# A new head: order of the first loads, where the small weights are prepared, and how group 1's x is loaded

## The diff under test

The first loads change their order. SyncE's queue: the taps, the left piece of group 0's x, its right piece, B in four transfers by 32 partitions, A, the four parts of W, ffn_bias, and the left piece of group 1's x; the right piece of group 1's x is issued after the 16 moves of group 0. ScalarE's queue: cond, ctx_w, chan_bias, lora_weights. Before, SyncE's was B, x of group 0, W; ScalarE's was the taps, the rest, and x of group 1 whole.

The moves of group 0 go four channels of the first half ahead, then the halves alternate. The selection tile pick has 32 columns instead of 128 and needs one copy instead of four; toep is built on 32 partitions and repeated on the other three quarters by VectorE (one) and ScalarE (two copies). ScalarE copies cond_t and ctxw_t, which VectorE did. LoRA's weights are spread over rows by a matmul and multiply A in its permuting copies, where they multiplied B; B is turned by one VectorE transpose, where it was four multiplies, four TensorE transposes and a ScalarE copy. TensorE computes the bias and the spread of the weights ahead of the first convolution, with some idle matmuls (keep_busy) between. ct_hi of channel 0 is made ahead of the last wt_hi.

The diff at its core (declarations of tiles and semaphores and TensorE's removed lines left out, marked with ...):

```diff
+        def repeat_toep(copy, a):
+            return copy(toep[a * SQ:(a + 1) * SQ], toep[0:SQ])
...
+            sp.dma_start(taps[:], conv_w.rearrange("o c k -> o (c k)")).then_inc(taps_in, LANDED)
+            sp.dma_start(xp[:, 0:CG, PAD:PAD + SPLIT_COL], x[:, 0:CG, 0:SPLIT_COL]).then_inc(x_left_in[0], LANDED)
+            sp.dma_start(xp[:, 0:CG, PAD + SPLIT_COL:PAD + L], x[:, 0:CG, SPLIT_COL:L]).then_inc(x_right_in[0], LANDED)
+            for q in range(QUADS):
+                sp.dma_start(b_nat[q * SQ:(q + 1) * SQ].rearrange("j i k r -> j i (k r)"),
+                             lora_b[2 * q:2 * q + 2].rearrange("i (j k) r -> j i (k r)", j=SQ)).then_inc(b_in, LANDED)
+            sp.dma_start(a_nat[:], lora_a.rearrange("i r l -> (i r) l")).then_inc(a_in, LANDED)
             for t in range(MT):
                 sp.dma_start(w_nat[:, t, :], ffn_w[t * P:(t + 1) * P, :]).then_inc(w_in[t], LANDED)
-
-            def move(g, b):
+            sp.dma_start(ffn_bias_rows[:], ffn_bias.rearrange("(a m) -> a m", a=1).to_broadcast([P, M])
+                         ).then_inc(ffn_bias_in, LANDED)
+            sp.dma_start(xp[:, CG:2 * CG, PAD:PAD + SPLIT_COL], x[:, CG:2 * CG, 0:SPLIT_COL]
+                         ).then_inc(x_left_in[1], LANDED)
+
+            def move(g, b, channels):
...
-            for b in range(HALVES):
-                move(0, b)
+            AHEAD = 4
+            move(0, 0, range(AHEAD))
+            for o in range(CG):
+                move(0, 1, range(o, o + 1))
+                if o + AHEAD < CG:
+                    move(0, 0, range(o + AHEAD, o + AHEAD + 1))
+            sp.dma_start(xp[:, CG:2 * CG, PAD + SPLIT_COL:PAD + L], x[:, CG:2 * CG, SPLIT_COL:L]
+                         ).then_inc(x_right_in[1], LANDED)
             for g in range(GROUPS - 1):
                 store(g, 0)
-                move(g + 1, 0)
+                move(g + 1, 0, range(CG))
                 store(g, 2)
-                move(g + 1, 1)
+                move(g + 1, 1, range(CG))
...
-            act.dma_start(taps[:], conv_w.rearrange("o c k -> o (c k)")).then_inc(taps_in, LANDED)
-            act.dma_start(lw_rows[:], lora_weights.rearrange("(a i) -> a i", a=1).to_broadcast([P, NL])
-                          ).then_inc(lw_in, LANDED)
             act.dma_start(cond_nat[:], cond).then_inc(cond_in, LANDED)
             act.dma_start(ctxw_nat[:], ctx_w).then_inc(ctxw_in, LANDED)
-            with nc.allow_non_contiguous_dma(reason="a column of 32 numbers"):
-                act.dma_start(chan_col[:], chan_bias.rearrange("(g o) -> o g", o=CG)).then_inc(chan_in, LANDED)
-            act.dma_start(a_nat[:], lora_a.rearrange("i r l -> (i r) l")).then_inc(a_in, LANDED)
-            act.dma_start(ffn_bias_rows[:], ffn_bias.rearrange("(a m) -> a m", a=1).to_broadcast([P, M])
-                          ).then_inc(ffn_bias_in, LANDED)
+            act.dma_start(chan_nat[:], chan_bias.rearrange("(g o) -> g o", o=CG)).then_inc(chan_in, LANDED)
+            act.dma_start(lw_nat[:], lora_weights.rearrange("(i a) -> i a", a=1)).then_inc(lw_in, LANDED)
...
-            act.wait_ge(bt_ps, 1)
-            nc.scalar.mul(bt[:].rearrange("k (p t) -> k t p", t=MT),
-                          ps_y[:, 2, :].rearrange("k (t p) -> k t p", t=MT), LORA_SCALE).then_inc(bt_ready, 1)
+            act.wait_ge(cond_ps, 1)
+            nc.scalar.copy(cond_t[:], ps_y[:, 2, 0:P]).then_inc(cond_t_ready, 1)
+            act.wait_ge(ctxw_ps, 1)
+            nc.scalar.copy(
+                ctxw_t[:].rearrange("d g (r o) -> d g r o", o=CG),
+                ps_conv[:, 2, 0:C].rearrange("d (g o) -> d g o", o=CG).unsqueeze(2).to_broadcast([P, GROUPS, ROWS, CG])
+            ).then_inc(cond_t_ready, 1)
+            act.wait_ge(toep_dve, 1)
+            for a in (2, 3):
+                repeat_toep(nc.scalar.copy, a).then_inc(toep_act, 1)
+            act.wait_ge(lw_ps, 1)
+            nc.scalar.mul(lw_scaled[:], ps_conv[:, 1, 0:1], LORA_SCALE).then_inc(lw_ready, 1)
             act.wait_ge(a_in, LANDED)
+            act.wait_ge(lw_ready, 1)
             for lt in range(KT):
-                permute_l(nc.scalar.copy, a_perm[:], a_nat[:], lt).then_inc(a_perm_ready, 1)
+                permute_l(lambda slots, picked: nc.scalar.mul(slots, picked, lw_scaled[:, 0:1]), a_perm[:], a_nat[:], lt
+                          ).then_inc(a_perm_ready, 1)
...
-            load_x(1)
             for lt in range(KT):
                 act.wait_ge(weff_ps, lt + 1)
                 nc.scalar.copy(wt_hi[:, lt, :], ps_conv[:, lt, :]).then_inc(wt_hi_ready, 1)
+                if lt == KT - 2:
+                    c_hi(0, 0)
             for g in range(GROUPS):
-                for o in range(CG):
+                for o in range(1 if g == 0 else 0, CG):
...
+            nc.vector.tensor_copy(pick[:].rearrange("k d (c s) -> k d c s", s=WIN), shifted).then_inc(pick_ready, 1)
             dve.wait_ge(taps_ps, 1)
             nc.vector.tensor_copy(taps_t[:], ps_y[0:CG * TAPS, 0, 0:C]).then_inc(taps_t_ready, 1)
-            dve.wait_ge(cond_ps, 2)
-            nc.vector.tensor_copy(cond_t[:], ps_y[:, 2, 0:P]).then_inc(cond_t_ready, 1)
-            for g in range(GROUPS):
-                nc.vector.tensor_copy(
-                    ctxw_t[:, g, :].rearrange("d (r o) -> d r o", o=CG),
-                    ps_y[:, 2, P + g * CG:P + (g + 1) * CG].unsqueeze(1).to_broadcast([P, ROWS, CG])
-                ).then_inc(cond_t_ready, 1)
+            dve.wait_ge(toep_ps, 1)
+            nc.vector.tensor_copy(toep[0:SQ].rearrange("p g k (s o) -> p (k s) g o", o=CG),
+                                  ps_y[0:SQ, 1, 0:SHIFTS * C].rearrange("p (j g o) -> p j g o", g=GROUPS, o=CG)
+                                  ).then_inc(toep_dve, 1)
+            dve.wait_ge(toep_dve, 1)
+            repeat_toep(nc.vector.tensor_copy, 1).then_inc(toep_dve, 1)
...
+                if g < 2:
+                    dve.wait_ge((x_left_in if i < 2 else x_right_in)[g], LANDED)
+                elif i == 0:
+                    dve.wait_ge(x_in[g - 2], LANDED)
...
-            dve.wait_ge(b_in, LANDED)
-            dve.wait_ge(lw_in, LANDED)
-            for t in range(MT):
-                nc.vector.tensor_tensor(
-                    b_col[:, t, :].rearrange("p (i r) -> p i r", i=NL), b_nat[:, :, t, :],
-                    lw_rows[:].unsqueeze(2).to_broadcast([P, NL, RANK]), ALU.mult
-                ).then_inc(b_col_ready, 1)
-            dve.wait_ge(toep_ps, 1)
-            nc.vector.tensor_copy(toep[:].rearrange("p g k (s o) -> p (k s) g o", o=CG),
-                                  ps_y[:, 1, 0:SHIFTS * C].rearrange("p (j g o) -> p j g o", g=GROUPS, o=CG)
-                                  ).then_inc(toep_ready, 1)
+            dve.wait_ge(chan_in, LANDED)
+            nc.vector.tensor_copy(chan_wide[:].rearrange("g (r o) -> g r o", o=CG),
+                                  chan_nat[:].unsqueeze(1).to_broadcast([GROUPS, ROWS, CG])).then_inc(chan_wide_ready, 1)
...
+            dve.wait_ge(b_in, LANDED * QUADS)
+            nc.vector.transpose(bt[:].rearrange("k (j m) -> k m j", j=SQ),
+                                b_nat[:].rearrange("j i k r -> j k i r")).then_inc(bt_ready, 1)
...
+            def keep_busy(times):
+                for _ in range(times):
+                    nc.tensor.matmul(ps_conv[:, 0, 0:P], ident[:], ident[:], start=True, stop=True)
+
             pe.wait_ge(ident_ready, 1)
-            for _ in range(WARM_UP):
-                nc.tensor.matmul(ps_y[:, 0, 0:P], ident[:], ident[:], start=True, stop=True)
+            keep_busy(WARM_UP)
             pe.wait_ge(taps_in, LANDED)
             nc.tensor.transpose(ps_y[0:CG * TAPS, 0, 0:C], taps[:], ident[0:C, 0:C]).then_inc(taps_ps, 1)
             pe.wait_ge(cond_in, LANDED)
             nc.tensor.transpose(ps_y[:, 2, 0:P], cond_nat[:], ident[:]).then_inc(cond_ps, 1)
-            pe.wait_ge(ctxw_in, LANDED)
-            nc.tensor.transpose(ps_y[:, 2, P:P + C], ctxw_nat[:], ident[0:C, 0:C]).then_inc(cond_ps, 1)
             pe.wait_ge(taps_t_ready, 1)
-            pe.wait_ge(pick_ready, QUADS)
+            pe.wait_ge(pick_ready, 1)
             for k in range(REACH):
                 for s in range(WIN):
                     j = k * WIN + s
-                    mm = nc.tensor.matmul(ps_y[:, 1, j * C:(j + 1) * C], pick[:, k * WIN - s + WIN - 1, :], taps_t[:],
+                    mm = nc.tensor.matmul(ps_y[0:SQ, 1, j * C:(j + 1) * C], pick[:, k * WIN - s + WIN - 1, :], taps_t[:],
                                           start=True, stop=True)
             mm.then_inc(toep_ps, 1)
-            pe.wait_ge(cond_t_ready, 1 + GROUPS)
-            pe.wait_ge(b_col_ready, MT)
-            for t in range(MT):
-                mm = nc.tensor.transpose(ps_y[:, 2, t * P:(t + 1) * P], b_col[:, t, :], ident[:])
-            mm.then_inc(bt_ps, 1)
-            pe.wait_ge(spread_ready, 1)
-            pe.wait_ge(chan_in, LANDED)
```

(98 more changed lines are left out.)

## What the kernel has to compute

```python
# grouped convolution over positions: 32 channels in 4 groups of 8, 9 taps, padding 4
c = conv_general_dilated(x, weight, window_strides=(1,), padding=[(4, 4)], feature_group_count=4)
ctx = einsum('nd,od->no', cond, c_weight)
c = c + ctx[:, :, None] + chan_bias[None, :, None]
# feed-forward over positions, with eight LoRA pairs of rank 16
h = einsum('bsd,nrd->nbsr', c, lora_A)
lora_out = einsum('nbsr,nor->bso', h, lora_B * (2.0 * lora_weights)[:, None, None])
out = x + einsum('bsd,od->bso', c, W) + ffn_bias + lora_out
```

## Baseline

| what | value |
|---|---|
| median of 3 runs | 149.22 us (148.75 to 149.57) |
| the profiled execution | 149.29 us, span of its records 147.5 us |
| PE busy | 136.1 us, 92% of the span |
| PEld busy | 100.3 us, 68% |
| POOL busy | 81.7 us, 55% |
| DVE busy | 68.0 us, 46% |
| ACT busy | 27.3 us, 19% |
| granted TensorE clock | 1.00 |
| DMA | 27.30 MB, mean 185 GB/s |

### Profiler output for the unedited kernel

How to read it: one execution, slowest core, us unless ns; L and a number is a source line. 1 busy time by engine, 2 the same in 40 slices (tenths; PEclk the granted TensorE clock), 3 DMA queues, 4 the chain that set the end, 5 groups by cost and what they waited for, 6 DMA issues and landing times.

```text
span 147.5 us, 2985 instructions
## 1 busy us (share of the span) xinstructions
PE 136.1 (92%) x1253; PEld 100.3 (68%) x1253; DVE 68.0 (46%) x106; ACT 27.3 (19%) x51; POOL 81.7 (55%) x63
## 2 busy tenths in 40 slices
PE   5059999896999999999999999999999999999992
PEld 5049845375874856888748568886584788888892
DVE  5031876535493815335936163179351721321321
ACT  0300650028600000242300003810000058000000
POOL 2001514002999999995999702996994039930000
DMA  5899195578496086499951685843028479232143
GB/s 99 249 377 352 27 359 202 143 172 208 111 399 255 10 206 218 119 297 299 373 198 39 152 245 133 248 190 142 4 70 203 161 182 292 95 142 94 53 159 126
DMA packets 17174, 27.30 MB, mean 185 GB/s; under 512 B 2792, under 2 KB 5256, under 8 KB 17160
## 3 DMA queue, kind: packets, MB, share of 16 engines
q1 hardware_dynamic: 13328, 20.19, 45.5%
q10 hardware_dynamic: 3832, 6.91, 13.7%
HBM read 10.32 MB, written 8.39 MB: 127 GB/s over the span
## 4 chain that ended last, share of the span: by engine, by line
PE 91%; DMA 5%; issue 2%; ACTq 1%; DVE 0%
PE ps_y L431 60%; PE ps_conv L419 16%; DMA cond_nat<-in_cond_dram 5%; PE ps_y L456 4%; PE ps_y L419 3%; PE ps_conv L483 2%; PE ps_conv L488 2%; PE ps_y L469 1%; PE ps_y L462 1%; ACTq L253 0%; PE ps_y L466 0%; PE ps_y L448 0%; ACTq L252 0%; DVE xp L404 0%; PE ps_y L450 0%
## 5 line engine op out<-in xcount | busy, mean ns | idle before, releaser
L229 POOL TENSOR_TENSOR ct_lo<-ct,ct_hi 128x512 fp32r<-128x512 f32 x32 | 40.4, 1292 | 29.6 <-ACT ct_hi L270 29.6
L224 POOL TENSOR_TENSOR xp<-xp,ffn_bias_rows 128x1024 f32<-128x1024 f32 x16 | 37.9, 2394 | 5.9 <-DVE xt L328 5.9
L349 DVE TENSOR_TENSOR xp<-ps_y,xp 128x512 f32<-128x512 f32 x31 | 21.2, 684 | 42.0 <-PE ps_y L431 42.0
L431 PE MATMUL ps_y<-wt_hi,ct_hi 128*128 128x512 f32 (+1 forms) x132 | 35.4, 390 | 1.2 <-issue 1.2
L431 PE MATMUL ps_y<-wt_lo,ct_hi 128*128 128x512 f32 (+1 forms) x132 | 34.6, 383 | 0.0
L431 PE MATMUL ps_y<-wt_hi,ct_lo 128*128 128x512 f32 (+1 forms) x132 | 34.5, 383 | 0.0
L270 ACT CAST ct_hi<-ct 128x512 fp32r<-128x512 f32 x32 | 19.0, 621 | 70.9 <-DMA ct<-conv 70.4
L431 PEld LDWEIGHTS ps_y<-wt_hi,ct_hi 128*128 128x128 f32 x132 | 23.9, 188 | 11.0 <-issue 6.4
L431 PEld LDWEIGHTS ps_y<-wt_lo,ct_hi 128*128 128x128 f32 x132 | 24.4, 188 | 5.0
L431 PEld LDWEIGHTS ps_y<-wt_hi,ct_lo 128*128 128x128 f32 x132 | 24.4, 188 | 5.0
L338 DVE TENSOR_TENSOR conv<-ps_conv,conv_bias 128x512 f32<-128x512 f32 x28 | 17.4, 684 | 16.6 <-PE ps_conv L419 16.6
(11 more groups left out here) (43 smaller groups left out, 41.1 us busy)
## 6 DMA issues: line engine op xcount, KB each, us to landing
ct<-conv SPq DMA_DIRECT2D x64, 128.0 KB, 2.5
out_dram<-xp SPq DMA_DIRECT2D x15, 512.0 KB, 3.4
xp<-in_x_dram ACTq DMA_DIRECT2D x3, 2048.0 KB, 7.8
xp<-in_x_dram SPq DMA_DIRECT2D x1, 1040.0 KB, 8.0
w_nat<-in_L_ffn_W_dram SPq DMA_DIRECT2D x4, 256.0 KB, 9.5
xp<-in_x_dram SPq DMA_DIRECT2D x1, 1008.0 KB, 11.5
b_nat<-in_L_ffn_lora_B_dram SPq DMA_DIRECT2D x1, 256.0 KB, 2.9
a_nat<-in_L_ffn_lora_A_dram ACTq DMA_DIRECT2D x1, 256.0 KB, 6.8
```

What stands on the lines that cost most here:

```text
L224: nc.gpsimd.tensor_tensor(part, part, ffn_bias_rows[:].unsqueeze(1).to_broadcast([P, 2, M]), ALU.add).then_inc(xres_ready, 1)
L229: nc.gpsimd.tensor_tensor(ct_lo[:, o, :], ct[:, o, :], ct_hi[:, o, :].bitcast(F32), ALU.subtract).then_inc(lo_ready, 1)
L349: nc.vector.tensor_tensor(row, ps_y[:, n % QUADS, :], row, ALU.add).then_inc(y_ready, 1)
L431: mm = nc.tensor.matmul(ps_y[:, bank, cols], c[:, n % CG, lt * P:(lt + 1) * P], w[:, lt, cols], start=(lt == 0 and c is ct_hi and w is wt_hi),
```

## A guess before measuring

The head before the first product was taken as bound by a chain from cond's landing. An earlier first convolution (7.1 us) plus early ct_hi (0.6 us) gave 7.7 us off 149.2: 141.5 us, range 139.5 to 144.5.

## Measured

New time over old: 0.942, so faster.

The changed kernel takes 140.41 us (median of 4 runs, 139.84 to 140.93) against 148.99 us for the kernel before on the same chip (4 runs, 148.75 to 149.57). The ratio is 0.942, with a 95% interval of 0.937 to 0.947: 8.6 us less. The profiled execution took 140.54 us, and its records span 138.8 us.

The account below looks back on a forecast made before the run.

Parts of the forecast that it names:

- everything ahead of the first product is a chain: Head, before 35.89 us: bound by a chain from cond's landing; the part after it, nearly gapless on TensorE, loses no matmul.
- cond lands near 3.5 us: Start of the head: cond, first of its queue, lands in 2.4 us or little more, where it took 7.07 us.
- the 24 selection matmuls take 3 us with a quarter of the columns: Head, after cond: these matmuls run from about 4.3 us in an estimated 3 us, where they took 5.26 us.
- the first convolution starts at 11.2 us: Head: toep near 9 us, left x piece near 8 us, turns of 2.43 us; start 7.1 us earlier than 18.36.
- bias work that would be done by then: Head, before the first convolution: bias work is finished by about 11.2 us; no time of its own was given.
- from there to the first product only 0.6 us are saved: First convolution to first product: 17.5 us before, less about 0.6 us because ct_hi of channel 0 is made early.
- the right piece of x, B, A and W are there before their use: Head: right piece and its turns ready before the second convolution; B, A, W land by about 15 us, used near 20.
- the head otherwise keeps its length: First convolution to first product: apart from the 0.6 us, this stretch should keep its 17.5 us.
- a late cond would cost 1 to 3 us: Head: a late cond or a late x was named as a more likely loss, each 1 to 3 us.
- the late right piece of group 1's x might make the kernel slower: After group 0's 16 moves: late landing stalls VectorE and starves TensorE, about 151 us; held unlikely, slower 0.04.

## Afterwards

### Why the prediction was right, and where its steps were off

The forecast was 141.5 us (139.5 to 144.5); measured were 140.41 us. The main cause of the gain is the order of the transfers. In the kernel before, cond was issued behind two transfers of its queue and landed 7.07 us later, at 8.91 us (in the changed kernel at 2.64 us), and a chain of TensorE's work hung on it. Two runs show the cause. With cond alone moved to the end of its queue, the changed kernel took 145.32 us against 149.42 for the kernel before, so only 4.1 of the 8.6 us were left. The kernel before with only the order of taps and cond, the order of the moves and the load of group 1's x changed took 143.77 us instead of 149.57, which is 5.8 us. The smaller part comes from engine work: with the selection tile at its old 128 columns the changed kernel took 142.86 us.

- That everything ahead of the first product is a chain, and that the rest keeps its length. Right: the first product moved from 35.89 to 27.30 us, and from there to the end of the records it is 111.6 us before and 111.5 after.
- That cond lands near 3.5 us. Right, and a little better: 1.9 us after its issue at 0.74 us, at 2.64 us.
- That the 24 selection matmuls take 3 us with a quarter of the columns. Right in direction, and twice too long: 1.42 us, from 5.26. With the 128 columns put back they took 5.20 us, and the first convolution started 3.59 us later; 1.74 us of that came back because the first two convolutions ran faster.
- That the first convolution starts at 11.2 us, when toep is ready near 9 us and the left piece of x, landed near 8 us, has been turned in 2.43 us. The time was nearly right (11.50 us), and that was in part luck: the reason was not the one given. The piece landed 6.2 us after its issue, toep was complete at 7.42 us, and the turns were over at 9.90 us. What ended last was TensorE's own list, which the prediction named only as bias work that would be done by then: the bias, the spread of the weights and the idle matmuls, 6.73 us from 4.77 on; its last piece is 1.58 us of idle matmuls. With cond put last, the list began 4.80 us later and the first convolution started 4.80 us later. No run leaves the idle matmuls out, so it is open whether they cost the 1.6 us up to the end of the turns or are worth them by keeping the clock.
- That from there to the first product only 0.6 us are saved, by making ct_hi of channel 0 early. Mis-sized: the stretch shrank by 1.73 us, from 17.53 to 15.80. The idle time ahead of the first product, which is the term that was priced, fell by 0.89 us, from 1.24 to 0.35. It stayed at 1.24 us in the kernel before with all of the new transfer order but ScalarE's old list, so the new order of the moves is not what shortened it. The other 0.84 us had no price: the first two convolutions took 8.25 us instead of 9.09. The first grew by 0.85 us and the second shrank by 1.69, mostly because a gap of 0.87 us in TensorE's work is gone. No run shows what causes either, so this part is luck as far as the prediction goes.
- That the right piece of x, B, A and W are there before their use. Right: the second half's turns ended at 13.42 us, ahead of the convolution that starts at 16.57 us, and W's last copy ended at 17.11 us, ahead of its use at 23.38 us.
- That the head otherwise keeps its length. This held only because of a part of the change to which the prediction gave no price. With the taps and cond put first in the kernel before, and nothing else, the first convolution started 5.23 us earlier and the kernel took 148.55 us (median of ten runs, one of which took 144.55) against 149.42. The earlier moves met the 2 MB load of group 1's x, took 6.0 us instead of 2.5 to land, TensorE stood still for 5.13 us, and then had half its clock. The moves in alternating order with the load in two pieces around them prevent this: with them, the same kernel takes 143.77 us; without them, the changed kernel took 146.50 us and kept 3.1 of its 8.6 us.
- That a late cond would cost 1 to 3 us. Too little: with cond issued 1.36 us later, at the end of its queue, it landed 4.98 us later and the kernel took 4.9 us more.
- That the late right piece of group 1's x might make the kernel slower, about 151 us. It did not: it landed 5.1 us after its issue at 29.91 us, VectorE waited 1.12 us, and TensorE needed it only for the convolution that starts at 44.75 us.

### What to carry to other kernels

Issue the small transfer that a chain of work hangs on before the large ones: 1.36 us of later issue was 5.0 us of later landing here. When a stage is made earlier, look at what its results will meet: a load placed for the old timing can land on top of the transfers that the next stage waits for, and TensorE's wait can then be paid a second time in clock, as it was here in nine runs of ten (5.13 us of wait and 2.7 us of clock in the one traced). Price a chain by the busy engine's own list too: a queue of small matmuls, 1.58 us of them idle ones, ended 1.6 us after the data that seemed to be the last.

### What the runs showed of the hardware that was not expected

The first convolutions run at two paces while the records show a granted clock of 1.00. The next two rows are the matmuls that read xt: in the changed kernel from 11.5 to 14.8 us, and in the one with 128 columns in the selection tile from 15.1 to 18.1 us. After the count stand the least, median and greatest duration in ns.

```profile
L441 PE MATMUL ps_conv<-xt,toep x64: 959/1056/1058, 11.4 to 14.5; 32*32 32x512 f32 x64
```

```profile
L438 PE MATMUL ps_conv<-xt,toep x96: 587/588/612, 15.0 to 17.8; 32*32 32x512 f32 x96
```

That is 1056 ns against 588 for the same matmul. A convolution of later groups takes 3.34 us, a pair 6.7; the first pair took 6.51 to 9.09 us in the eight kernels traced. The slow pace is one part of that spread; the other is the gap in the second convolution, 0.87 us in the kernel before and 0.59 us in the same kernel with the new transfer order. DMA traffic alone does not explain the pace: in the kernel with cond last the slow matmuls lasted past 20 us (median 1052 ns between 20.0 and 20.5 us), and these windows of it show the DMA share at 0.06 from 18 us on:

```profile
16.30:18.00 1.70, 1.70 (x34) 0.44 (x34) 1.70 (x2) 1.70 (x7) 0.63 (x1) 1.00 1.03 333
18.00:21.10 3.10, 3.10 (x80) 1.60 (x64) 0.16 (x1) 1.25 (x4) 1.73 (x1) 1.00 0.06 19
```

What sets it stays open. It was longest in that kernel, where TensorE had stood idle for 4.7 us earlier in the head, and absent in the one with 128 columns, where it had not. But the kernel before had stood idle for 5.2 us, and its slow pace lasted only from 18.3 to about 20 us; and with the taps and cond first the same kernel had no such idle time and still began at 1057 ns. No run isolates it.
